# Graph kernel: node features between the two gather phases in seven pipelined groups, and ScalarE's work in the first stretch placed anew

## The diff under test

The features of the nodes are made in seven groups of seven blocks. VectorE joins and takes statistics by group; ScalarE normalizes (it was VectorE's) and turns copies over two buffers; TensorE transposes one block while the block before is copied; VectorE takes the attention's sums of a whole group in four operations. The window fetches come in two halves, and so does the work on them. The scatter of 49 columns moves from the next part of the program into this one, in two halves; the node rows are stored by group, and the experts' weights are loaded at its end. The small work on segment borders goes into the second stretch. The ring of the second list has four buffers. In the first stretch ScalarE's ticks, counts and messages get other places between the parts of the sort, the rest of the messages no longer follows the sort, the first ids are loaded in even pieces, and GpSimd clears half of the sums after the window fetch.

```diff
-    RING = 3
+    RING = 4
...
-        TICK_END = (2, 3, 5, 6, 8, 9, 11, 13, 15, 17, 19, 22, 25, TICKS, TICKS, TICKS)
-        COUNT_END = (13, 15, 19, 22, 26, 29, 34, 38, 43, 48, B + 1)
+        TICK_END = (3, 4, 7, 8, 11, 13, 16, 18, 21, 24, TICKS)
+        COUNT_END = (12, 14, 17, 20, 23, 25, 28, 32, 36, 39, 43, B + 1)
...
-        Y_FROM = {12: (0, 8), 13: (8, 16), 14: (16, 24), 15: (24, 36), 16: (36, B)}
-        ROUND_AT = (10, 13)
+        Y_FROM = {11: (0, 6), 12: (6, 24), 13: (24, B)}
+        ROUND_AT = (6, 11)
...
+            clear(0)
             pool.wait_ge(win_ready, 1)
             pool.wait_ge(sorted_out, 16)
...
+            clear(1)
...
-            messages(*Y_FROM[TURNS])
...
+        GR = 7
+        NG = B // GR
+        HALF = (0, B // 2 + 1, B)
+        DONE = (0, B // 2, B)
...
         @block.gpsimd
...
-            pool.wait_ge(w_at, 1)
+            for h in range(2):
+                for b in range(HALF[h], HALF[h + 1]):
+                    pool.indirect_dma_start(win2[:, b, :], None, flat, ...).then_inc(w_in[h], 16)
+            pool.wait_ge(z_out, 16 * (SLOTS * HEADS // 512))
+            for h in range(2):
+                pool.wait_ge(w_ready, h + 1)
+                pool.wait_ge(x_node, -(-DONE[h + 1] // GR))
+                for b in range(DONE[h], DONE[h + 1]):
+                    pool.indirect_dma_start(first_dram, ..., node[:, b, RW:FW], ...).then_inc(m_spread, 16)
...
         @block.vector
...
+            def combine(g):
+                for b in range(g * GR, (g + 1) * GR):
+                    s.did(dve.scalar_tensor_tensor(out=res[:, b, :], in0=acc[:, b, 0:D], scalar=den[:, b:b + 1],
+                                                   in1=res[:, b, :], op0=ALU.mult, op1=ALU.add))
+                s.settle()
+                for n in range(GR):
+                    s.did(dve.bn_stats(stats[:, n, :], res[:, g * GR + n, :]))
+                s.settle()
+                for n in range(GR):
+                    s.did(dve.bn_aggr(mean[:, g * GR + n, :], stats[:, n, :]))
...
+            def heads(g):
+                dve.wait_ge(x_h, (g + 1) * GR)
+                hb = p_g[g % 2][:, 0:GR * HE].rearrange("p (b w) -> p b w", w=HE)
...
+            for g in range(NG + 2):
+                if g < NG:
+                    combine(g)
+                if 0 <= g - 1 < NG:
+                    deviation(g - 1)
+                if g == NG - 2:
+                    places_of(0)
+                if g == NG - 1:
+                    filled_of(0)
+                if 0 <= g - 2 < NG:
+                    heads(g - 2)
+            places_of(1)
+            filled_of(1)
...
         @block.scalar
...
+                for b in range(g * GR, (g + 1) * GR):
+                    after(act, x_tp, b - 2)
+                    nc.scalar.activation(xn[:, b % 3, :], res[:, b, :], ACT.Identity, scale=rstd[:, b:b + 1],
+                                         bias=nbias[:, b:b + 1]).then_inc(x_xn, 1)
+                    if b:
+                        turned(b - 1)
...
         @block.tensor
...
+            for b in range(B):
+                turn_over(b)
+                if b:
+                    heads(b - 1)
```

More of the change, by code:

```diff
@@ L190, in gps_kernel @@
     bst = sb("bst", [P, B, 6])
+    opens = samples
+    spare = bst[:].rearrange("p b w -> p (b w)")
+    first_i = spare[:, 208:209].bitcast(I32)
+    carry_i = spare[:, 216:217].bitcast(I32)
+    broken = spare[:, 224:225]
+    base2 = spare[:, 64:64 + B]
+    win2_at = spare[:, 128:128 + B].bitcast(I32)
     kvks = sb("kvks", [P, 4 * P])
@@ L343, in _ @@
         def _(sp):
-            sp.wait_ge(pad_made, 2)
+            sp.wait_ge(pad_made, 1)
+            sp.wait_ge(dve_done, 1)
             for g in range(2):
                 parts, cols, first, second = EDGES[g]
-                sp.dma_start(raw[g][0][0:parts, 0:cols], first).then_inc(ids_in[g], 16)
-                sp.dma_start(raw[g][1][0:parts, 0:cols], second).then_inc(ids_in[g], 16)
+                even = parts // 16 * 16
+                for lo, hi in ((0, even), (even, parts)):
+                    for k, ends in enumerate((first, second)):
+                        if lo < hi:
+                            sp.dma_start(raw[g][k][lo:hi, 0:cols], ends[lo:hi, :]).then_inc(ids_in[g], 16)
                 if g == 0:
@@ L406, in _, with clear @@
                                pattern=[[-P, B]], channel_multiplier=-1).then_inc(made, 1)
-            for c in range(NCK):
-                pool.wait_ge(y_out[y_part(c)], 16 * sum(y_part(n) == y_part(c) for n in range(NCK)))
-                pool.memset(acc[:, c * CH:chunk(c)[-1] + 1, :], 0.0).then_inc(made, 1)
+            def clear(part):
+                for c in range(NCK):
+                    if y_part(c) == part:
+                        pool.wait_ge(y_out[part], 16 * sum(y_part(n) == part for n in range(NCK)))
+                        pool.memset(acc[:, c * CH:chunk(c)[-1] + 1, :], 0.0).then_inc(made, 1)
+            clear(0)
             pool.wait_ge(win_ready, 1)
@@ L609, in _ @@
             for part in range(TURNS):
-                while ticks < TICK_END[part]:
+                while part < len(TICK_END) and ticks < TICK_END[part]:
                     tick(ticks)
                     ticks += 1
-                if part < len(COUNT_END):
-                    count(COUNT_END[part])
                 for r in range(2):
@@ L617, in _ @@
                         edge_weights(r)
+                if part < len(COUNT_END):
+                    count(COUNT_END[part])
                 if part in Y_FROM:
@@ L747, in gps_kernel @@
         oT = sb2("oT", [P, 2, P])
-        spare = bst[:].rearrange("p b w -> p (b w)")
         norm = spare[:, 0:MH]
         half_at = spare[:, MH:MH + B]
+        through = spare[:, 192:193]
         seen = pick
@@ L948, in _ @@
                     spread_half(1)
+                if s == JOIN0:
+                    nc.tensor.matmul(p_turn[:, 0:1], down[:], dst2[:, SLOTS - 1:SLOTS], start=True, stop=True).then_inc(w_prev, 1)
+                if s == JOIN0 + 2:
+                    pe.wait_ge(w_open, 1)
+                    nc.tensor.matmul(p_turn[:, 1:2], up[:], opens[:, 0:1], start=True, stop=True).then_inc(w_next, 1)
         @block.vector
@@ L999, in unpack, with segments @@
                 dve.nop().then_inc(picked, 1)
+            def segments(n):
+                r.settle()
+                if n == 0:
+                    dve.wait_ge(g_seen, 1 + B)
+                    r.step(dve.tensor_scalar(base2, passed[:], -0.5, float(SLOTS // 2 - 1), ALU.mult, ALU.add))
+                    r.step(dve.tensor_scalar(base2, base2, 0.0, float(P), ALU.max, ALU.mult))
+                    r.did(dve.tensor_copy(win2_at, base2))
+                if n == 1:
+                    r.did(dve.tensor_copy(first_i, dst2[:, 0:1]))
+                    r.did(dve.tensor_tensor(opens[:, 1:SLOTS], dst2[:, 1:SLOTS], dst2[:, 0:SLOTS - 1], ALU.not_equal))
+                if n == 2:
+                    dve.wait_ge(w_prev, 1)
+                    r.step(dve.tensor_tensor(opens[:, 0:1], dst2[:, 0:1], p_turn[:, 0:1], ALU.not_equal))
+                    r.step(dve.tensor_tensor(opens[:, 0:1], opens[:, 0:1], ident[:, 0:1], ALU.max))
+                    dve.nop().then_inc(w_open, 1)
+                if n == 3:
+                    r.did(dve.tensor_reduce(broken, opens, AX.X, ALU.max))
+                if n == 4:
+                    dve.wait_ge(w_next, 1)
+                    r.step(dve.tensor_tensor(through, ident[:, P - 1:P], p_turn[:, 1:2], ALU.add))
+                    r.step(dve.tensor_tensor(through, through, broken, ALU.max))
+                    r.step(dve.tensor_scalar(through, through, -FAR, FAR, ALU.mult, ALU.add))
+                    r.step(dve.scalar_tensor_tensor(out=through, in0=opens[:, 0:1], scalar=FAR, in1=through,
+                                                    op0=ALU.mult, op1=ALU.add))
+                    r.step(dve.tensor_tensor(through, through, dst2[:, 0:1], ALU.add))
+                    r.step(dve.tensor_copy(carry_i, through))
             def features(b):
@@ L1150, in gps_kernel, with carve, part @@
     end_i = sb("end_i", [P, B], I32)
-    carry_i = sb("carry_i", [P, 1], I32)
-    first_i = sb("first_i", [P, 1], I32)
     reset = sb("reset", [P, SLOTS])
+    b1c = sb("b1c", [P, EXPERTS * FC])
     keep = lists[:, 0:SLOTS]
-    broken = sb("broken", [P, 1])
+    TG = 4
+    SLOT = (EXPERTS - 1) * D
+    N_SLOT = (2 * EXPERTS * 2 * FH + 2 * FC * TG * P + TG * EXPERTS * D) // SLOT
+    BIG_SIZE = XNT + B * YW
+    def carve(buf, size):
+        at = [0]
+        def part(*shape):
+            n = 1
+            for v in shape:
+                n *= v
+            v = buf[:, at[0]:at[0] + n]
+            at[0] += n
+            assert at[0] <= size
+            return v
+        return part
+    SLOT_AT = BIG_SIZE - (2 * EXPERTS * 2 * FH + 2 * FC * TG * P + TG * EXPERTS * D)
+    assert SLOT_AT + TG * EXPERTS * D >= XNT
```

(143 more changed lines are left out.)

187 lines of the change are left out of this document (64 added, 123 removed).

## What the kernel has to compute

```python
edge_index = jnp.stack([src, dst])                     # 106250 edges
xn = _layernorm(x)                                     # x: 6250 x 256
x = x + gnn(xn, edge_index) + linear_attention(xn)     # edge-gated mean; 8 heads of 32
x = x + ffn(_layernorm(x))

# gnn: neigh = x[col]; w = sigmoid(relu(neigh @ W1 + b1) @ W2 + b2)
#      out = segment_sum(neigh * w, row) / segment_sum(w, row)
# linear_attention: q, k through elu + 1; (q @ sum(k v)) / (q . sum k), then @ wo + bo
# ffn (a graph attention gates four experts; 131072 edges plus self loops):
h = (x @ W_gat).reshape(M, HEADS, NUM_EXPERTS)         # 4 x 4
a_src = (h * att_src).sum(-1); a_dst = (h * att_dst).sum(-1)
e = leaky_relu(a_src[src] + a_dst[dst], 0.2)
alpha = exp(e - segment_max(e, dst)[dst]) / denominator
agg = segment_sum(h[src] * alpha, dst) + b_gat
scores = layernorm(agg).mean over heads; top 2 of 4, softmax -> g
out = sum over experts of g * (gelu(x @ W1[e] + b1[e]) @ W2[e] + b2[e])
```

## Baseline

| what | value |
|---|---|
| median of three runs | 3389.57 us |
| the profiled execution: its own time, its span | 3396.31 us, 3394.5 us |
| GpSimd, TensorE, VectorE, ScalarE busy | 2014.6, 2019.5, 1511.9, 975.4 us |
| first gather of the first list, of the second list | 329.72 us, 1855.8 us |
| last gather of the second list | 3207.1 us |
| 1600 to 1650 us: TensorE, VectorE, ScalarE, GpSimd busy | 19.91, 11.61, 4.09, 0.00 us |
| 2000 to 3200 us: TensorE, GpSimd busy | 796.25, 868.85 us |
| granted TensorE clock, 1500 to 1800 us | 0.50 |
| gathers of the second list: mean, issue time between | 963 ns, 0.30 us |

### Its profile

How to read it: one execution, slowest core, us unless ns; L and a number is a source line. 1 busy time by engine, 2 the same in 40 slices (tenths; PEclk the granted TensorE clock), 3 DMA queues, 4 the chain that set the end, 5 groups by cost and what they waited for, 6 DMA issues and landing times. The chain is left out here.

```text
span 3394.5 us, 27728 instructions
## 1 busy us (share of the span) xinstructions
PE 2019.5 (59%) x6838; PEld 1314.6 (39%) x6838; DVE 1511.9 (45%) x3999; ACT 975.4 (29%) x2311; POOL 2014.6 (59%) x2097
## 2 busy tenths in 40 slices
PE   0881878888776777722336188888888888700000
PEld 0660555555554555511223044444444444500000
DVE  7768666666677776664210121122222222211119
ACT  7653333333444446200001022222222222200000
POOL 0003777777777777751006777777666666777650
PEclk9655999999988888855557599999999999855555
DMA  3003333333344444550024112122112121211146
GB/s 100 1 13 103 102 103 102 103 103 105 103 113 115 117 122 119 111 87 9 0 7 84 19 32 36 30 36 36 36 30 36 36 36 36 39 24 17 22 111 205
DMA packets 185573, 223.61 MB, mean 66 GB/s; under 512 B 66177, under 2 KB 149338, under 8 KB 185301
## 3 DMA queue, kind: packets, MB, share of 16 engines
q0 software_dynamic: 80000, 130.79, 19.2%
q1 hardware_dynamic: 105428, 91.19, 9.3%
HBM read 172.67 MB, written 49.17 MB: 65 GB/s over the span
## 5 line engine op out<-in xcount | busy, mean ns | idle before, releaser
L1531 POOL DMA_INDIRECT big<-node_dram,src x1024 | 985.7, 963 | 366.8 <-issue 307.8
L839 POOL DMA_INDIRECT g_rows<-y_dram,lists x880 | 859.1, 976 | 281.9 <-issue 252.2
L852 PE MATMUL g_sum<-g_rows,g_hot 128*128 128x257 f32 x1760 | 531.8, 454 | 268.6 <-DMA g_rows<-y_dram,lists 262.4
L1560 PE MATMUL f_h<-pair,big 128*128 128x512 f32 (+1 forms) x832 | 400.5, 638 | 255.5 <-ACT pair L1624 168.0
L968 DVE TENSOR_TENSOR big<-big,g_sum 128x257 f32 x880 | 371.5, 422 | 369.1 <-PE g_sum L852 281.9
L852 PEld LDWEIGHTS g_sum<-g_rows,g_hot 128*128 128x128 f32 x1760 | 370.4, 221 | 396.7 <-DMA g_rows<-y_dram,lists 321.4
L1573 PE MATMUL f_y<-big 128*128 128x256 f32 x1568 | 387.3, 390 | 0.7 <-DVE big L1687 0.7
L1560 PEld LDWEIGHTS f_h<-pair,big 128*128 128x128 f32 x832 | 168.4, 215 | 463.5 <-issue 195.2
L1687 DVE TENSOR_TENSOR big<-f_y,big 128x256 f32<-128x256 f32 x147 | 62.4, 425 | 630.3 <-PE f_y L1575 526.7
L1573 PEld LDWEIGHTS f_y<-big 128*128 128x128 f32 x1568 | 287.0, 190 | 102.1 <-issue 71.3
L1630 ACT ACTIVATE big<-f_h,b1c 128x512 f32<-128x512 f32 (+1 forms) x208 | 136.5, 662 | 474.7 <-PE f_h L1560 474.3
(11 more groups left out here) (322 smaller groups left out, 2701.7 us busy)
## 6 DMA issues: line engine op xcount, KB each, us to landing
big<-delta_dram SPq DMA_DIRECT2D x49, 384.0 KB, 4.6
delta_dram<-big SPq DMA_DIRECT2D x36, 512.0 KB, 3.0
big<-node_dram,src POOLq DMA_INDIRECT x1024, 2.4
g_rows<-y_dram,lists POOLq DMA_INDIRECT x880
value_dram<-m_stream SPq DMA_DIRECT2D x32, 384.0 KB, 2.4
y_dram<-big SPq DMA_DIRECT2D x6, 1028.0 KB, 6.0
big<-in_x_dram SPq DMA_DIRECT2D x6, 1024.0 KB, 13.6
big<-in_x_dram SPq DMA_DIRECT2D x48, 128.0 KB, 2.4
```

What stands on the lines that cost most here:

```text
L839: pool.indirect_dma_start(rowsg[:, t % G, :], None, y_dram, bass.IndirectOffsetOnAxis(ap=idx1[:, t:t + 1], axis=0)).then_inc(gath[n % STEP ...
L852: nc.tensor.matmul(p_sum[j][:, 0:YW], hot[:, t % G, :], rowsg[:, t % G, :], start=True, stop=True).then_inc(g_mm, 1)
L1531: pool.indirect_dma_start(rec[:, k % RING, c, :], None, node_dram, bass.IndirectOffsetOnAxis(ap=src2[:, k * KC + c:k * KC + c + 1], axis=0 ...
L1560: mm = nc.tensor.matmul(p_h[f % 2][:, 0:nt * P], W1[:, e, c, f * P:(f + 1) * P], xt[:, c, 0:nt * P], start=(c == 0), stop=(c == 1))
```

## Forecast, written ahead of the run

The prediction took GpSimd to bound the kernel in both gather phases. Savings of 216 us between the phases, 50 us from the fourth buffer and 18 us in the first stretch sum to 284 us, giving 3106 us (range 3062 to 3160).

## Timing with the edit

New time over old: 0.9219, so faster.

The changed kernel takes 3126.05 us, the median of four runs (3121.98 to 3129.12), beside 3389.0 us for the kernel before in the same runs. The ratio is 0.9219 with a 95% interval of 0.9207 to 0.9231: 263 us less. The profiled execution has a span of 3122.9 us, 271.6 us under that of before.

What follows compares the result with a forecast made beforehand.

Steps and rivals of the forecast that it cites:

- the second stretch: From the first gather of the first list to the first window fetch; the forecast counted 0 us of change.
- The ring: Second gather phase: a fourth buffer takes away most of GpSimd's 59.0 us of waits, saving 50 us.
- the features between the gather phases: Between GpSimd's two gather phases: first gather of the second list near 1640 us in place of 1855.8, saving 216 us.
- The pace of the loop: Loop between the gather phases: paced by TensorE at 1.9 us a block, 49 blocks take 93 us.
- Behind the scatter: Between the scatter's second half and the second list's first gather: change of block and first column take 5 us.
- joins and statistics: VectorE's work between the gather phases: about 59 us for 49 blocks after the change.
- The first stretch: Before the first gather phase: ticks and messages placed anew and the evener load save perhaps 18 us.
- The slower side: Second gather phase: experts become the bound with TensorE at low clock, adding over 300 us, about 3420 us; chance 0.02.

## Review

### Why the prediction was right, and in which steps it missed

The forecast was 3106 us (3062 to 3160) by 284 us saved; the kernel takes 3126.05 us, 263 us less, inside the range and 20 us slower than the likeliest case.

**Main cause, as forecast: the features between the gather phases.** The forecast said that a block's round trip over four engines of 4.3 us stands between GpSimd's two phases, and that 216 us of it would go. From the first window fetch to the first gather of the second list it was 378.7 us and is 145.5 us: 233.1 us less. Three things did it. The loop over 49 blocks fell from 209.0 to 70.6 us; it begins 15.4 us after the first fetch in place of 82.4 us, beside the joins and fetches; and half of the scatter runs beside it. Each was put back: one block at a time costs 65.7 us (3191.72 us); the old order around the loop 45.8 us (3171.89 us); a scatter that waits for the last node row 27.7 us (3153.71 us); old order and full round trip of each block together 149.4 us (3275.44 us).

In the traces this last kernel needs 294.1 us for the stretch, so it has 148.6 of the 233.1 us back. The other 84.6 us are what it keeps of the change: 43.4 us behind the loop (31 us of it because half the scatter is already done), 36.5 us of the loop, and 4.6 us ahead of it. The loop's own fall of 138.4 us splits in the same way: 70.9 us by having two blocks under way, 31.0 us between a loop of one block at a time with the sums taken by group (141.5 us, the joins beside it) and one with the sums taken block by block (172.5 us, the joins ahead of it), and 36.5 us from there to the kernel before, whose loop is a run-time loop and has VectorE normalize; these two were not told apart.

**The pace of the loop was mis-sized.** The forecast took 1.9 us a block, a little over TensorE's matmul time before (19.9 of 50 us busy, 1.7 us a block), hence 93 us for the loop, a last node row near 1590 us and a first gather near 1640 us. These windows show the loop before,

```profile
1559.50:1768.00 208.50, 84.20 (x294) 59.45 (x294) 47.66 (x241) 18.23 (x49) 0.00 (x0) 0.50 0.00 0
```

and after (length, then busy us of TensorE's matmuls and weight loads, VectorE, ScalarE, GpSimd, the granted clock, the DMA share and GB/s):

```profile
1494.00:1565.00 71.00, 59.71 (x298) 58.65 (x298) 46.43 (x154) 45.29 (x105) 51.78 (x51) 0.50 0.28 47
```

The same 49 blocks have 84.2 us of matmul busy time when each stands alone and 59.7 us when they follow one another at the same clock of 0.50, while the weight loads stay at 59 us. With only one block at a time put back the matmuls were busy for 85.3 us again. So the duration of matmuls that stand alone was taken for what they cost in a row. The Trainium skill, page "Perfetto Trace Analysis", section "Identifying the Most-Contended Engine", says that matmul busy time does not tell how close a kernel is to the roofline, because pipelined matmuls look smaller in a trace, and names the weight loads' busy share as one of two measures to take instead. The two windows fit that: the weight loads hardly differ, and after the change they fill 58.65 of 71 us.

The loop was 22.4 us shorter than forecast, but not all of it arrived. The second half of the scatter could have started at 1576.0 us, when the last window work was done; it started at 1582.0 us, because GpSimd was still at the first half. Behind the scatter 10.7 us passed where the forecast had 5. The first gather came at 1624.35 us, and the stretch gave 17 us more than forecast. GpSimd's own fetches and scatter now fill 130.6 of its 145.5 us, and by these times a last node row some 6 us later would have cost nothing; a still faster loop gives nothing more. One figure of the forecast that no term of its sum uses does not come out either: 485, 427 and 149 ns for 49 blocks are 52 us of joins and statistics, not 59.

**The ring: about the size, not the reason.** The forecast said that two pieces of experts take 35 us and fit into the 40 us of a chunk's gathers, so that a fourth buffer removes most waits, 50 us. The waits fell from 59.0 to 8.4 us, the phase from 1351.3 to 1311.2 us, and with three buffers put back the kernel took 3170.03 us, 44.0 us more. TensorE's 35 us were about right (35.8 and 33.0 us). What the forecast left out is the chunk's own work on ScalarE and VectorE, which stands in one chain with the pieces and leaves TensorE idle for 10.7 and 9.3 us. So a chunk takes 44.4 us before, after, and with three buffers, and the experts' last first-layer matmul comes the same 1107 to 1109 us after the first gather. The forecast's premise that GpSimd bounds this phase did not hold in full before: GpSimd waited about 4.2 us in each of 14 chunks. The fourth buffer is worth about one chunk of gathers that GpSimd has ahead when the experts end (the last gather starts 43.0 us earlier). With 8.4 us of waits left, a fifth could give little more. Of the 50.6 us of waits that went, 40.1 us arrived: 3.7 us are now the usual 0.3 us between gathers, and a gather took 969 ns in place of 963, 6 us in all.

**The first stretch: the wrong sign.** The forecast gave 18 us for the new places and the even load, because part of 50.1 us of VectorE's waits for ScalarE's copies would go. They grew to 68.2 us, and the first gather came 4.6 us later. A tick, one turn of ScalarE's side work between two copies for the sort, is a round trip to TensorE of 5.98 us, with ScalarE idle for 4.05 us of it, and the new order puts three ticks into five parts of the sort that had two; there VectorE waits 8.4 to 10.3 us for the copy back, and 2.1 to 4.3 us with the old places put back. With the old places alone put back the kernel took 3111.22 us, 14.8 us less, and the first gather came at 320.5 us. In the traces the places cost 13.8 us, and the rest of the change in this stretch, load and clearing, gave 9.2 us (329.7 to 320.5 us). The 9.2 us are weakly held: the profiled execution of before was 7 us above its median, and in the kernels with the new places the first gather lies anywhere from 334.4 to 339.2 us. The forecast gave its 18 us without a working; what it did not price is the length of the chain placed between two of ScalarE's copies. This step missed by 22.6 us and the ring by 9.9 us, while the stretch between the gathers gave 17 us and the second stretch 3 us more than forecast: together the 12.4 us by which the traces' 271.6 us fall short of 284. The 9 us between the profiled executions and the medians come on top.

**The slower side.** Its condition was that the experts become the bound at a low clock throughout. A chunk with its two pieces does set the pace for 1107 us, but it did so before, at the same 44.4 us; the granted clock over that stretch was 0.89 before and is 0.91 after. The forecast also had the experts start no later than the gathers. They started 42.9 us ahead of the first gather before and 2.6 us behind it after, and it cost nothing, as their last first-layer matmul comes 1106.9 and 1107.1 us after the first gather.

### What to carry to other kernels

Between two phases of a bound engine, look for the loop whose items make a round trip over several engines, and price it after the change by what each engine must do for one item when items follow one another, not by durations taken from the slow loop. Where a third engine does odd work between the steps of a chain, count the length of that work as a chain, waits included: three ticks of 5.98 us cost more than their 1.9 us each of ScalarE suggest. The same goes for a pace: two pieces of 35.8 us and the 10.7 us of work that TensorE waits for behind them are one chain, and not two loads that overlap. A deeper ring between a producer and a slower consumer buys one more buffer of lead at the end of the phase, and no faster pace.

### What the runs showed of the hardware

A block of the loop before takes 4.29 us and one of the run with the full round trip put back 3.52 us, though ScalarE's normalization there takes 0.60 us against VectorE's 0.41. One visible difference is an idle time on VectorE in the kernel before, where the loop is a run-time loop with computed addresses and not written out; its timeline:

```profile
1605.79 0.30 DVE L1301 TENSOR_REDUCE node<-x_prod 128x16 f32 x2
1606.86 0.41 DVE L1292 TENSOR_SCALAR x_xn<-res,mean,rstd 128x256 f32 x1 [0.77 <-DVE node L1301]
```

Over 49 blocks 0.77 us make 38 us, and the loop lengths differ by 36.5 us (209.0 and 172.5). The match is not exact: in the other run 0.09 us stand at that place, and its normalization takes 0.19 us longer, so 0.28 us of a block differ elsewhere. That the run-time loop is the cause was not isolated: the two kernels also differ in the engine of the normalization. TensorE's granted clock was 0.50, 1.2 GHz, in the slow loop and in the fast one, though its matmuls were busy for 40% of the one and 84% of the other; the loop got shorter without any help of the clock.
